# A recommender kernel in another order: K0 half rows between the attention's layers, rows weighed a chunk later, tile turns later, two accumulator pairs for the last tile

## The chip, the cores and the metric

The kernel runs on one NeuronCore of a Trainium2 chip. The metric is the device time of one execution in microseconds (us), lower is better; the time of a kernel is the median of its runs.

## The reference

1024 rows (B) are scored. Each has an item, two levels, an embedding and a history of 50 items. The parts that set the work:

```
target = item_table[item_id] + gelu(LN(item_emb @ mm_w + mm_b))
seq_emb = item_table[item_seq]                                   # 1024 x 50 x 128, gathered
x = concat([t, seq_emb, t - seq_emb, t * seq_emb])               # t is target, repeated
scores = relu(x @ aw1 + ab1) @ aw2 + ab2                         # masked, softmax over the 50
hist_feat = sum_s(weights * seq_emb)
sparse = [like, view, item, image, hist];  se = sparse * gate    # gate: a small net on the means
vids = se[:, :4] @ bil_W;  bil = vids_i * se_j  (10 products)
dnn_in = concat(se, bil)                                         # 1024 x 1920
for i in range(2): xc = dnn_in * (xc @ cross_K[i] + cross_bias[i]) + xc
h = gelu(LN(xc @ w1 + b1));  h = gelu(LN(h @ w2 + b2));  y = sigmoid(h @ w3 + b3)
```

`cross_K[i]` is 1920 x 1920 in f32.

## The kernel before

The rows are four tiles (`NT`) of 128. The history of a tile is five chunks (`CPT`) of ten items, so there are 20 chunks; the first five (tile 0) run alone, the other 15 (`n` from `FIRST` = 5) share TensorE (PE) with cross layer 0. The five engines run programs of their own, written out by hand, that wait on semaphores; each executes in program order, and so the order of the lines is the schedule.

**A chunk.** GpSimd (POOL) gathers ten times 128 rows into one of five `seq` buffers (`RING`) and waits for `s_slot`, which VectorE (DVE) raises when it has weighed the rows of the chunk five back. PE turns the ten blocks into `pT` (`chunk_turn`, L1253). ScalarE (ACT) copies `pT` to `s_t` (L621); DVE multiplies it by the target into `p_t` (`chunk_product`, L873). PE runs the first attention layer from both (`chunk_hidden`, L1273, into `pH`), DVE takes the relu (`chunk_relu`, L883, `act_h`), PE the scores (`chunk_scores`, L1289, into `pM`), DVE the running maximum (`chunk_max`, L892 to L899), ACT the exponentials (L625), and DVE weighs the ten rows into `hist` (`chunk_rows`, L905 to L913).

**The end of a tile.** DVE closes the softmax and begins the gate (`end_tile`, L942 to L959), ACT takes a tanh (`tile_gates`), DVE and ACT scale the fields of `dnn_in` in `x0b[t % 2]` (`x0_rows`, L968 to L983, and `x0_fields`), and PE turns them (`x0_turn`, L1361, L1362) through `pT` and `pM` to `x0T` and `lev_t` (`x0_out`, ACT L682, L683 and DVE L988, L859).

**Cross layer 0 (K0).** For each tile `cross_K[0]` comes twice by halves of its columns (1024 and 896, wide and narrow). A half is 13 units; a unit is one block of 128 rows of K against the tile's `x0T` (L1395, two matmuls in f32, shown as four), and the rows for the two levels come from a small `table` instead (L1391, built by L1343 and L1345). There are 104 units, 26 for each tile. A half is summed in `pA`, two PSUM banks; when it is complete, DVE multiplies it into `x0b` (`half_done`, L1011), PE turns the results by banks (`x1_turn`, L1373), and ACT and DVE split them (`x1_hi` L688, `x1_lo` L859). The next half can begin in `pA` only after `half_done`. The last 26 units (tile 3, from `SPLIT` = 78) run in fp32r with K split in a high and a low part: ACT writes the one (`split_k`, L704), DVE the other (L859), and PE does three matmuls for each bank (L1405 to L1407). SyncE (SP) loads K units by DMA into 12 slots, at the end into six, each when an earlier unit has been used.

**Cross layer 1** follows by 15 blocks of 128 columns (`block_rows`, L1486 to L1488), each split by ACT and DVE (`split_w`, L717 and L859). The first is loaded into `x0b[0]`, and SP issues that load behind the last K0 load. Then come `w1`, `w2` and `w3`.

In the loop over `n` PE's order before is: units (4, 3 or 4 of them), `chunk_hidden(n)`, `chunk_turn(n + 1)`, at most one unit, `chunk_scores(n)`. After a tile's last chunk (`n` = 9, 14) the turn of the tile stands behind the next chunk's hidden layer.

## Time and profile before

| | us |
|---|---|
| median of 3 runs | 612.98 (612.57, 612.98, 699.57) |
| the profiled execution | 609.22, span 607.4 |
| PE busy | 547.9 (90%) |
| DVE, POOL, ACT busy | 322.2, 202.4, 144.8 |
| bytes from HBM | 86.7 MB, 143 GB/s over the span |
| granted PE clock, mean | 0.917 |

All times of the trace are us from the span's start. A row of a timeline is: start, length, engine, source line, operation, written tile <- read tiles, partitions x elements, how many instructions are merged, and in brackets the idle time ahead with its releaser. The clock is a share of 2.4 GHz. PE has two levels, 1.2 and 2.4 GHz, so a mean of 0.94 says that 6% of the pulses were withheld, which is the low level for 12% of the stretch. In a row of windows each busy time is followed by the number of instructions; the last three numbers are the granted clock, the busy share of the 16 DMA engines and GB/s.

Lengths of the steps, at the full clock where they are PE's, read from the timeline between 98 and 230 us:

| step | us |
|---|---|
| PE: `chunk_turn`; `chunk_hidden`, half on `s_t`, half on `p_t`; `chunk_scores` | 1.1; 1.1, 1.2; 1.0 |
| PE: a wide, a narrow unit; `x1_turn`; `x0_turn` | 1.75, 1.53; 0.5; 1.9 |
| ACT: `s_t` copy; tanh of a gate; x1 high part; `x0T` copy | 1.23; 0.21; 0.59; 1.45 |
| DVE: relu; x1 low part; `chunk_rows`; `chunk_max`; `p_t` | 0.82; 0.69; 3.5; 0.9; 1.49 |
| DVE: `end_tile` with the reset; `x0_rows`; `half_done` | 2.4; 3.1; 1.2 |

The slices of the page (each 15.2 us), with PE's busy tenths and the clock:

```
PE   3497788999999979799999887799999999999997
PEclk9567569999986999869989998899999999999999
```

### The profile page before, as it was taken

The page shows a single profiled execution, that of the slowest core. Times are in us where ns is not written, and L with a number is a line of the kernel's source. Part 1 is how long each engine was busy: PE and PEld are TensorE (multiplying, and loading weights), DVE is VectorE, ACT ScalarE, POOL GpSimd, SP SyncE. Part 2 cuts the span into 40 slices and gives each one's busy share as a digit, 9 for nine tenths or more (in the row PEclk, how much of TensorE's full clock was granted, in tenths as well). Part 3 has the DMA queues.
Part 4 walks back from the last instruction along what each step waited for, and adds up shares of the span by engine and source line. Part 5 has one row for each costly group of instructions (what it writes and reads, how often), then busy time and mean ns, then how long its engine had stood idle before and what let it go on. Part 6 is the DMA issues. An engine that isn't in the chain of part 4 may idle for free.

```text
span 607.4 us, 6498 instructions
## 1 busy us (share of the span) xinstructions
PE 547.9 (90%) x2390; PEld 377.5 (62%) x2390; DVE 322.2 (53%) x744; ACT 144.8 (24%) x197; POOL 202.4 (33%) x219
## 2 busy tenths in 40 slices
PE   3497788999979999799999887799999999999997
PEld 2364534555646555455545566688888888888885
DVE  2366665357574456745564685543535454544234
ACT  2122104111122111121103373431313131312214
POOL 6777777777777777720000000000000000000011
PEclk9567569999986999869989998899999999999999
DMA  4961215766763776635455485734242424232100
GB/s 97 329 226 49 52 52 191 216 210 203 257 219 95 226 235 220 191 102 185 132 153 181 154 294 180 212 101 128 67 123 72 119 77 115 68 104 57 49 1 0
DMA packets 59006, 87.16 MB, mean 143 GB/s; under 512 B 9159, under 2 KB 39942, under 8 KB 58975
## 3 DMA queue, kind: packets, MB, share of 16 engines
q1 hardware_dynamic: 52447, 73.37, 38.0%
q0 software_dynamic: 6528, 13.38, 8.3%
q8 instruction: 19, 0.31, 0.2%
q14 instruction: 12, 0.10, 0.1%
HBM read 86.73 MB, written 0.00 MB: 143 GB/s over the span
## 4 chain that ended last, share of the span: by engine, by line
PE 75%; DVE 13%; ACT 3%; issue 3%; DMA 3%; POOL 2%; SPq 0%; POOLq 0%; DVEq 0%; ACTq 0%
PE pA L1395 17%; PE pA L1486 9%; PE pA L1487 9%; PE pA L1488 8%; PE pH L1273 6%; PE pM L1289 4%; PE pT L1253 4%; DVE hist L910 3%; PE pT L1528 2%; PE pT L1530 2%; PE pT L1529 2%; POOL seq L588 1%; DMA x0b<-in_L_rec_cross_K 1%; PE pT L1361 1%; DVE p_t L873 1%
## 5 line engine op out<-in xcount | busy, mean ns | idle before, releaser
L588 POOL DMA_INDIRECT seq<-in_L_rec_item_table,idx x200 | 193.3, 966 | 61.0 <-issue 60.7
L1395 PE MATMUL pA<-k_slot,x0T 128*128 128x512 f32 (+1 forms) x312 | 135.4, 584 | 0.0
L598 POOL TENSOR_TENSOR spread<-spread,minus_half 128x1 f32<-128x1 f32 x8 | 4.4, 550 | 335.1 <-DVE spread L1192 335.1
L1395 PEld LDWEIGHTS pA<-k_slot,x0T 128*128 128x128 f32 x312 | 59.6, 197 | 58.4 <-issue 51.8
L1486 PE MATMUL pA<-x,w_hi 128*128 128x512 f32 x225 | 88.7, 394 | 3.4 <-DVE x0b L1011 3.4
L1487 PE MATMUL pA<-x,w_hi 128*128 128x512 f32 x225 | 88.4, 393 | 0.0
L1488 PE MATMUL pA<-x,w_lo 128*128 128x512 f32 x225 | 88.3, 392 | 0.0
L717 ACT CAST w_hi<-w_raw 128x1920 fp32r<-128x1920 f32 (+1 forms) x19 | 32.8, 1726 | 127.6 <-PE pA L1488 108.2
L910 DVE SCALAR_TENSOR_TENSOR hist<-seq,exps,hist 128x128 f32<-128x128 f32 x200 | 54.5, 346 | 0.7
L1051 DVE SCALAR_TENSOR_TENSOR xf<-pA,vec,x0T 128x512 f32<-128x512 f32 x15 | 11.3, 750 | 77.4 <-PE pA L1488 77.4
L1486 PEld LDWEIGHTS pA<-x,w_hi 128*128 128x128 f32 x225 | 42.8, 190 | 12.7 <-DVE w_lo L859 3.8
L859 DVE TENSOR_TENSOR w_lo<-w_raw,w_hi 128x1920 fp32r<-128x1920 f32 (+1 forms) x19 | 38.9, 2047 | 19.9 <-ACT w_hi L717 19.9
L1487 PEld LDWEIGHTS pA<-x,w_hi 128*128 128x128 f32 x225 | 42.7, 190 | 8.8
L1488 PEld LDWEIGHTS pA<-x,w_lo 128*128 128x128 f32 x225 | 42.7, 190 | 8.8
L873 DVE TENSOR_TENSOR p_t<-pT,target 128x1280 f32<-128x1280 f32 x20 | 29.8, 1491 | 31.6 <-ACT s_t L621 30.8
L883 DVE TENSOR_TENSOR act_h<-pH,u_neg 128x640 f32<-128x640 f32 x20 | 16.5, 824 | 51.9 <-PE pH L1273 51.4
L1289 PEld LDWEIGHTS pM<-vec,act_h 128*128 128x128 f32 x200 | 27.5, 212 | 17.7 <-DVE act_h L883 10.0
L1253 PE MATMUL pT<-ident,seq 128*128 128x128 f32 x200 | 32.1, 320 | 6.7 <-DMA seq<-in_L_rec_item_table,idx 4.9
L621 ACT COPY s_t<-pT 128x1280 f32<-128x1280 f32 x20 | 24.5, 1225 | 54.0 <-PE pT L1253 53.9
L1289 PE MATMUL pM<-vec,act_h 128*128 128x2 f32 x200 | 27.6, 263 | 10.4 <-DVE act_h L883 7.8
L1273 PE MATMUL pH<-s_t,w_s 128*64 128x512 f32 (+1 forms) x160 | 30.7, 511 | 3.9 <-ACT s_t L621 3.9
L1253 PEld LDWEIGHTS pT<-ident,seq 128*128 128x128 f32 x200 | 28.3, 170 | 8.1 <-DMA seq<-in_L_rec_item_table,idx 5.7
(206 smaller groups left out, 663.2 us busy)
## 6 DMA issues: line engine op xcount, KB each, us to landing
k_slot<-in_L_rec_cross_K SPq DMA_DIRECT2D x54, 512.0 KB, 4.9
k_slot<-in_L_rec_cross_K SPq DMA_DIRECT2D x54, 448.0 KB, 4.4
w_raw<-in_L_rec_cross_K SPq DMA_DIRECT2D x14, 960.0 KB, 5.6
w_raw<-in_L_rec_w SPq DMA_DIRECT2D x5, 768.0 KB, 4.6
seq<-in_L_rec_item_table,idx POOLq DMA_INDIRECT x200, 2.6
x0b<-in_L_rec_cross_K SPq DMA_DIRECT2D x1, 960.0 KB, 8.6
w<-in_L_rec_w SPq DMA_DIRECT2D x1, 512.0 KB
emb<-in_r_item_emb_d SPq DMA_DIRECT2D x1, 256.0 KB, 2.9
```

What stands on the lines that cost most here:

```text
L588: nc.gpsimd.indirect_dma_start(seq[n % RING][:, q, :], None, items, bass.IndirectOffsetOnAxis(ap=idx[:, t, s0 + q:s0 + q + 1], axis=0))\
L717: nc.scalar.copy(w_hi[j][:, 0:width], raw[:, 0:width]).then_inc(s_wh, 1)
L859: return nc.vector.tensor_tensor(to, of, hi, ALU.subtract)
L873: nc.vector.tensor_tensor(p_t[:, :].rearrange("p (s b) -> p s b", b=P), pT[:, 0:CW * P].rearrange("p (s b) -> p s b", b=P), target[:, t * ...
L910: v.done(nc.vector.scalar_tensor_tensor(out=h[:, q % 2, :], in0=seq[n % RING][:, q, :], scalar=exps[:, q:q + 1], in1=h[:, q % 2, :], op0=A ...
L1253: ins = tr(pT[:, q * P:(q + 1) * P], seq[n % RING][:, q, :], ident[:, :])
L1273: ins = mm(pH[h * HID:(h + 1) * HID, s0 * P:(s0 + ns) * P], w[:, :], x[:, at:at + ns * P], start=(w is w_s), stop=(w is w_p))
L1289: ins = mm(pM[:, s:s + CH + 1:CH], act_h[:, s * P:(s + 1) * P], vec[:, R_AW2:R_AW2 + 2], start=True, stop=True)
L1395: ins = mm(accs[j], x0T[:, t, k, :], slots[slot_of(u)][:, j * BANK:j * BANK + acc_width(2 * h + j)], start=False, stop=(k == KT - 1))
L1486: mm(acc, hi, x1[:, :, 0, k, :], start=(k == 0), stop=False)
L1487: mm(acc, hi, x1[:, :, 1, k, :], start=False, stop=False)
L1488: ins = mm(acc, lo, x1[:, :, 0, k, :], start=False, stop=(k == KT - 1))
```

## The change

The arithmetic, the tiles and the loads are the same; the order and a few buffers change.

- Units. The fixed pattern `units_at`/`unit_between` is replaced by two tables: for chunks 4 to 19 `BETWEEN` units stand between `chunk_hidden(n)` and `chunk_scores(n)`, and `BEHIND` units behind `chunk_turn(n + 1)`. 61 units lie in the loop, 65 before; eight stand between the last scores and the last tile's turn, seven before.
- Rows. `chunk_rows(n - 1)` now stands in chunk `n`, ahead of `chunk_max(n)`; `end_tile` of tile `t` in the first chunk of tile `t + 1` behind those rows, and `x0_rows`, `x0_fields` in its second chunk.
- Tile turns. `x0_turn(1)` and `x0_turn(2)` move from chunks 10 and 15 to chunks 11 and 17, behind the first of the units between.
- DVE does `half_done` ahead of `chunk_max`, and `chunk_product(n + 1)` always behind it. `field_sums` are spread over chunks 6, 7 and 9.
- One of the table's four banks is summed between the scores of chunk 3 and the turn of chunk 4. ACT's copy of the table's first half stands behind the gate and the fields of tile 0.
- Last tile. Halves 5 and 7 are summed in `pH` (`half_acc`), so a half doesn't wait for the `half_done` ahead of it but for that of two back. In the loop over halves 6 and 7 `split_k(u + 3)` stands ahead of `x1_hi`/`x1_lo`, and `split_k(u + 5)` ahead of the second.
- The first block of layer 1 is split in two pieces, 7 and 8 blocks of 128 rows (`split_w0`, semaphores `s_wh0`, `s_wl0`), with `half_done(7)` between them on DVE; PE begins with the first piece. `b1_rows(3)`, which writes `pH`, moves behind the block.

```diff
+    BETWEEN = (0, 2, 2, 2, 3, 2, 2, 3, 3, 3, 3, 2, 2, 3, 3, 3)
+    BEHIND = (1, 1, 1, 1, 2, 2, 2, 2, 1, 1, 2, 2, 2, 2, 1, 0)
...
     def round_at(n):
+        at = n - FIRST - 4
+        return 2 * (at // 3) + at % 3 if at >= 0 and at % 3 < 2 else None
...
+        def half_acc(i):
+            return pH if i == 5 or i == 7 else pA
...
 @block.scalar
-            table_hi(0)
             tile_gates(0)
             x0_fields(0)
+            table_hi(0)
             table_hi(1)
...
+                if n % CPT == 0 and n > FIRST:
+                    tile_gates(n // CPT - 1)
                 if n + 1 < NC:
                     chunk_copy(n + 1)
                 chunk_exp(n)
-                if n % CPT == CPT - 1:
-                    tile_gates(n // CPT)
...
 @block.vector
             for n in range(FIRST, NC):
+                if n % CPT == 1 and n > FIRST + 1:
+                    x0_rows(n // CPT - 1)
                 chunk_relu(n)
...
+                if turn_at(n) is not None:
+                    x0_out(turn_at(n))
+                if n > FIRST:
+                    chunk_rows(n - 1)
+                if n % CPT == 0 and n > FIRST:
+                    end_tile(n // CPT - 1)
+                    start_tile(n)
...
+                if half_at(n) is not None:
+                    half_done(half_at(n))
                 chunk_max(n)
-                chunk_rows(n)
+                if n + 1 < NC:
+                    chunk_product(n + 1)
...
                 split_k(u + 2)
+                split_k(u + 3)
                 x1_lo(2 * i - 2)
-                split_k(u + 3)
                 split_k(u + 4)
+                split_k(u + 5)
                 x1_lo(2 * i - 1)
...
-            split_w(0)
+            split_w0(True)
             half_done(7)
+            split_w0(False)
...
 @block.tensor
+                if n + 2 == FIRST:
+                    table_bank(0, 0)
...
             for n in range(FIRST, NC):
-                for u in units_at(n):
-                    unit(u)
                 chunk_hidden(n)
...
+                first, *rest = units_between(n)
+                unit(first)
+                if turn_at(n) is not None:
+                    x0_turn(turn_at(n), n + 1, n)
+                for u in rest:
+                    unit(u)
+                chunk_scores(n)
+                if n + 1 < NC:
+                    chunk_turn(n + 1)
+                for u in units_behind(n):
+                    unit(u)
...
-            for t in range(NT):
+            for t in range(3):
                 b1_rows(t)
+            pe.wait_ge(s_wl0, 1)
+            block_rows(0, range(0, 4))
+            x1_turn(14, NC)
+            block_rows(0, range(4, 7))
             pe.wait_ge(s_wl, 1)
-            pe.wait_ge(s_x1l, 14)
-            pe.wait_ge(s_x1b, 15)
```

PE at the turn of tile 1, before: the last K0 unit of chunk 10, its hidden layer (`s_t`, `p_t`), the turn of the tile (`x0b`, `lev_b`), its scores (`act_h`), and the transposes of chunk 11 (`seq`).

```order
L1395 MATMUL pA<-k_slot,x0T 128x512
L1395 MATMUL pA<-k_slot,x0T 128x384
L1273 MATMUL pH<-s_t,w_s 64x512 x2
L1273 MATMUL pH<-s_t,w_s 64x128 x2
L1273 MATMUL pH<-p_t,w_p 64x512 x2
L1273 MATMUL pH<-p_t,w_p 64x128 x2
L1361 MATMUL pT<-ident,x0b 128x128 x12
L1361 MATMUL pM<-ident,x0b 128x128 x3
L1362 MATMUL pM<-ident,lev_b 128x128
L1289 MATMUL pM<-vec,act_h 128x2 x5
L1253 MATMUL pT<-ident,seq 128x128 x10
L1391 MATMUL pA<-table,lev_t 128x512 x2
```

PE at the turn of tile 1 in the changed kernel: the end of chunk 11's hidden layer, a unit, the turn, two units, its scores, the transposes of chunk 12 (line numbers here are those of the changed file).

```order
L1307 MATMUL pH<-p_t,w_p 64x128 x2
L1432 MATMUL pA<-k_slot,x0T 128x512
L1432 MATMUL pA<-k_slot,x0T 128x384
L1394 MATMUL pT<-ident,x0b 128x128 x12
L1394 MATMUL pM<-ident,x0b 128x128 x3
L1395 MATMUL pM<-ident,lev_b 128x128
L1432 MATMUL pA<-k_slot,x0T 128x512
L1432 MATMUL pA<-k_slot,x0T 128x384
L1432 MATMUL pA<-k_slot,x0T 128x512
L1432 MATMUL pA<-k_slot,x0T 128x384
L1324 MATMUL pM<-vec,act_h 128x2 x5
L1287 MATMUL pT<-ident,seq 128x128 x10
```

The turn has moved from chunk 10 to chunk 11, and a K0 unit (two rows of `k_slot`) now stands ahead of it and two behind it, where before hidden layer, turn, scores and transposes followed each other with nothing between.

DVE at the end of tile 1, before: the rows of chunk 9 (`hist<-seq`), the product of chunk 10 (`p_t`), and `end_tile` down to the gate's input.

```order
L910 SCALAR_TENSOR_TENSOR hist<-seq,exps,hist 128x128 x10
L913 SCALAR_TENSOR_TENSOR total<-total,exps,part_sum 128x1
L873 TENSOR_TENSOR p_t<-pT,target 128x1280
L942 RECIPROCAL total<-total 128x1
L943 TENSOR_TENSOR hist<-hist 128x128
L945 TENSOR_SCALAR hist<-hist,total 128x128
L947 TENSOR_REDUCE z_hist<-hist 128x1
L949 SCALAR_TENSOR_TENSOR squeeze<-gate_w,z_hist,pre 128x2
L953 TENSOR_SCALAR squeeze<-squeeze 128x2
L955 SCALAR_TENSOR_TENSOR gate_in<-gate_w,squeeze 128x5
L959 SCALAR_TENSOR_TENSOR gate_in<-gate_w,squeeze,gate_in 128x5
```

DVE at the same place in the changed kernel: in chunk 10 the relu, the low part of an x1 bank (`x`), the rows of chunk 9, and the first steps of `end_tile`.

```order
L907 TENSOR_TENSOR act_h<-pH,u_neg 128x640
L883 TENSOR_TENSOR x<-pM,x 128x512
L929 TENSOR_SCALAR hist<-hist,exps 128x256
L930 TENSOR_REDUCE part_sum<-exps 128x1
L934 SCALAR_TENSOR_TENSOR hist<-seq,exps,hist 128x128 x10
L937 SCALAR_TENSOR_TENSOR total<-total,exps,part_sum 128x1
L966 RECIPROCAL total<-total 128x1
L967 TENSOR_TENSOR hist<-hist 128x128
L969 TENSOR_SCALAR hist<-hist,total 128x128
L971 TENSOR_REDUCE z_hist<-hist 128x1
L973 SCALAR_TENSOR_TENSOR squeeze<-gate_w,z_hist,pre 128x2
L977 TENSOR_SCALAR squeeze<-squeeze 128x2
```

The rows of chunk 9 and `end_tile` now stand behind the relu of chunk 10. Behind them come the reset of the sums, `chunk_max(10)` and only then the product of chunk 11, and `x0_rows(1)` behind that product.

## Rows read from the trace of the kernel before

**Rows 1.** Windows of the core: busy us by engine, granted clock, DMA share, GB/s.

```profile
102.00:314.00 212.00, 199.92 (x896) 115.16 (x896) 121.84 (x363) 34.29 (x58) 122.20 (x128) 0.94 0.61 191
340.00:388.00 48.00, 40.51 (x178) 31.64 (x176) 31.80 (x32) 24.26 (x29) 0.00 (x0) 0.96 0.66 222
360.00:365.00 5.00, 3.72 (x17) 2.65 (x15) 4.49 (x5) 3.54 (x4) 0.00 (x0) 1.00 0.96 346
388.00:405.50 17.50, 14.07 (x55) 11.21 (x56) 6.63 (x6) 4.34 (x4) 0.00 (x0) 0.80 0.42 114
```

**Rows 2.** Waits of PE, 102 to 314 us: total, times, longest.

```profile
PE pT L1361 <- DVEq L983: 3.9, 1, 3.9
PE pT L1361 <- DVE x L859: 3.6, 1, 3.6
PE pM L1289 <- DVE lev_t L859: 2.7, 2, 1.3
...
PE pM L1289 <- DVE act_h L883: 1.3, 2, 0.9
PE pH L1273 <- DVE p_t L873: 0.7, 1, 0.7
```

**Rows 3.** Timeline of PE, 90 to 260 us: start, length, form, idle ahead.

```profile
110.56 1.30 PE L1273 MATMUL pH<-s_t,w_s 128*64 128x512 f32 x8
...
180.01 2.82 PE L1361 MATMUL pT<-ident,x0b 128*128 128x128 f32 x12 [3.85 <-DVEq L983]
...
187.16 2.38 PE L1253 MATMUL pT<-ident,seq 128*128 128x128 f32 x10
...
190.18 8.18 PE L1395 MATMUL pA<-k_slot,x0T 128*128 128x512 f32 x16
...
216.79 7.11 PE L1395 MATMUL pA<-k_slot,x0T 128*128 128x512 f32 x16
```

**Rows 4.** Timeline of all engines around the end of tile 1.

```profile
169.92 2.78 DVE L910 SCALAR_TENSOR_TENSOR hist<-seq,exps,hist 128x128 f32<-128x128 f32 x10
...
172.98 1.49 DVE L873 TENSOR_TENSOR p_t<-pT,target 128x1280 f32<-128x1280 f32 x1
...
178.78 1.13 DVE L979 SCALAR_TENSOR_TENSOR x0b<-fv,gate,x0b 128x128 f32<-128x128 f32 x4
```

**Rows 5.** Timeline of all engines, 56 to 126 us: first table bank, transposes of chunk 5.

```profile
85.50 1.12 PE L1343 MATMUL pA<-x0b,mark 1*128 1x512 f32 x2
...
86.55 3.68 PE L1345 MATMUL pA<-k_slot,cate_cols 128*128 128x512 f32 x4
...
102.02 1.29 PE L1253 MATMUL pT<-ident,seq 128*128 128x128 f32 x10 [1.79 <-ACT x0T L683]
...
103.34 1.23 ACT L621 COPY s_t<-pT 128x1280 f32<-128x1280 f32 x1 [1.47 <-PE pT L1253]
...
104.60 1.49 DVE L873 TENSOR_TENSOR p_t<-pT,target 128x1280 f32<-128x1280 f32 x1 [3.17 <-ACT s_t L621]
```

**Rows 6.** Waits of PE, 314 to 400 us.

```profile
PE pA L1405 <- DVE k_split L859: 5.7, 4, 1.5
PE pA L1486 <- DVE x0b L1011: 3.4, 1, 3.4
PE pA L1391 <- DVE x0b L1011: 1.8, 2, 1.5
PE pM L1373 <- DVE x L859: 1.6, 1, 1.6
```

**Rows 7.** Chain of work that ended last, from the load of cross layer 1 on.

```profile
379.18 8.57 DMA x0b<-in_L_rec_cross_K
387.77 1.81 ACT w_hi L717
389.61 2.16 DVE w_lo L859
```

**Rows 8.** Timeline of POOL, its last gather.

```profile
261.99 0.94 POOL L588 DMA_INDIRECT seq<-in_L_rec_item_table,idx  x1 [0.30 <-issue]
```

More of the change, by code:

```diff
@@ L1115, in _ @@
             for n in range(FIRST, NC):
-                ends, g = n % CPT == CPT - 1, n // CPT
-                if x0_at(n) is not None:
-                    x0_rows(x0_at(n))
+                if n % CPT == 1 and n > FIRST + 1:
+                    x0_rows(n // CPT - 1)
                 chunk_relu(n)
@@ L1462, in _ @@
+            unit(5 * KU + 5)
             pe.wait_ge(s_x0v, NT)
             x1_turn(8, NC)
[L1464 to L1465 removed]
+            unit(5 * KU + 6)
+            unit(5 * KU + 7)
             x1_turn(9, NC)
[L1467 removed]
+            for u in range(5 * KU + 8, 6 * KU):
                 unit(u)
```

188 lines of the change are left out of this document (91 added, 97 removed).

## Prediction

> **What bounds it now.** I read the page first: PE is busy for 90% of the span, no other engine for over 53%. Then the windows by stage. From 405 us on PE has no gap; the change touches nothing there. What it can win lies before. While the attention of tiles 1 to 3 shares PE with K0 (102 to 314 us), PE is busy for 199.9 of 212 us and its clock is 0.94; in the last tile's K0 (340 to 388) for 40.5 of 48 us at 0.96; around the first block of layer 1 (388 to 405.5) for 14.1 of 17.5 us at 0.80 [rows 1]. DVE and ACT have room in all of them.
>
> The list of PE's waits says what ends its gaps. In the first stage two gaps of 3.9 and 3.6 us stand ahead of a tile's turn (L1361), with 2.7 us in two ahead of the scores behind it; 1.3 us wait for a relu and 0.7 us for a `p_t` [rows 2]. The timeline shows what such a gap costs besides: behind the 3.85 us at 180.01 the transposes of a chunk take 2.38 us [rows 3] against 1.29 us elsewhere [rows 5], and eight f32 pairs of a K0 half (four units) 8.18 us against 7.11 [rows 3]. That is the low level of the clock, granted when PE has been idle. The reason for the gap stands on DVE: the rows of chunk 9 run to 172.7, the product to 174.5, then `end_tile` and `x0_rows` without a pause to 179.9 [rows 4], and the turn starts 0.1 us behind. All of it follows the scores of chunk 9, and PE has four units and one hidden layer to cover it.
>
> **The attention stage, part by part.** Gross, the gaps are 3.9 + 3.6 + 2.7 + 1.3 + 0.7 = 12.2 us [rows 2]. The withheld clock is 0.06 x 212 = 12.7 us [rows 1]; where PE is idle anyway it costs nothing, and if all of the 10.2 us of gaps at the tile ends lay at the low level, 5.1 us of it would be such. So 7.6 to 12.7 us; I take 10, as the two stretches behind the gaps look alike. Gross 22.2 us.
>
> The new order puts waits back. I walk chunk 10 from the end of its hidden layer (time 0), with the lengths of the table. PE: x1 turn 0.5, two narrow units 3.1, scores 1.0, transposes 1.1, so 5.7; two units behind, 8.8. DVE: relu 0.9 and the x1 low part to 2.0, rows of chunk 9 to 5.5, `end_tile` and reset to 7.9, maximum to 8.9. ACT has `tile_gates(1)` ahead of its copy of chunk 11, so it copies from 8.2 to 9.5, and the product runs from 9.5 to 11.0. PE waits 0.7 us for `s_t`, and 0.4 us for `p_t`. Then `x0_rows(1)` runs to 14.1, while PE ends the hidden layer at 12.3 and a unit at 13.8: 0.4 us ahead of the turn. The turn (1.9 us) is followed by two units (3.1), which cover the copies to `x0T` and the relu. So the gap of 5 us in a piece becomes three below 1 us, with work between. For tile 2 the rows are ready a chunk before its turn, so it has the first two only. Together 2.6 us.
>
> In chunks 11 and 17 `half_done` stands behind the rows of a chunk, and the next half's first matmul may wait for it. Nothing of before shows this pair in this stage; bounds are 0 and the 1.5 us of the longest such wait in the last tile [rows 6]. By the walk it is 0.5 us; two are 1.0. With one unit behind the transposes (chunks 4 to 7, 12, 13, 18, all wide): `p_t` ends at 106.09, 2.8 us behind the transposes [rows 5]; a unit (a quarter of 7.11) and the 1.1 us of the hidden layer's first half (1.30 us long with its drain [rows 3]) cover 2.85. So nothing to 0.2 us each, and 0.5 once in chunk 7, where `raw_products` and `field_sums` stand ahead of the product: 1.0 in all. New waits 4.6, rounded to 5. Net gain 17 (bounds: 22 with none, 8 if each new wait is three times as long).
>
> The four units that leave the loop are done behind it, so they neither cost nor gain. The eight units (13 us) ahead of the last tile's turn cover the chain of maximum, rows, `end_tile` and `x0_rows` (some 10.5 us) as seven did.
>
> **The table.** One bank takes 4.7 us there, 85.50 to 90.2, at the low clock [rows 5]. Ahead of chunk 4's transposes it holds them back by as much, of which little more than 1 us is covered, as DVE is then at the rows of chunk 3. In exchange the table behind chunk 4 is shorter by that bank, PE works longer without a gap and may be granted the full clock earlier. But then the turn of tile 0 waits for DVE's chain from the scores of chunk 4, and PE has 8.4 us of table for some 10 us of chain. ACT's table copy no longer stands ahead of the gate, which gives back 1.7 us of that chain. Sum zero; bounds a gain of 2, a loss of 4 if the 2 us of gap ahead of the turn with the 1.8 us behind it [rows 5] bring the low clock.
>
> **The last tile.** PE's waits are 5.7 us for K's low parts in four, 1.8 us for `half_done` in two, and 1.6 us for an x1 low part ahead of a turn [rows 6]. The 5.7 us arise as `split_k(u + 3)` stands behind an x1 part that needs a turn on PE, two units before its own unit; the change takes it ahead. The 1.8 us go with the second pair of accumulators. The 1.6 us go since `half_done(4)` and two more units stand ahead of the second x1 turn. Clock: 0.04 x 48 = 1.9 us [rows 1]. Gross 11.0. Against it: the first splits of half 6 come close behind `half_done(5)`, 0.5 us; and the loads. From unit 84 on 20 loads and the first block of layer 1, 10.6 MB, must come while PE does these units. At 222 GB/s, the mean of 340 to 388, that is 48 us, as long as the stretch is now; at 346 GB/s, with the DMA engines 96% busy [rows 1], 31 us. PE alone needs some 38 us. The engines are 66% busy now, so there is room for 38, but the wide units use 512 KB in 1.41 us, 370 GB/s, with six slots ahead to even it out. I put 1.5 us on it. Net 9.
>
> The Trainium skill (DMA: Bandwidth & Descriptors, Where 436 GB/s comes from) says that for loads from HBM a core's share of HBM binds, about 358 GB/s. This trace agrees as far as it goes (346 GB/s in its densest 5 us [rows 1]). By the page 10.6 MB would need an estimated 30 us, less than PE's, so the sum would stay; but a steady run of wide units would be held to 1.46 us each, some 0.5 us over half 6, of the size put above.
>
> **The first block of layer 1.** Its load is issued at 379.18, lands at 387.75, is split in 1.81 and 2.16 us [rows 7], and half 7's first bank of `half_done` stands ahead of the block: 3.4 us of gap [rows 6]. With 7 of 15 parts the splits take 1.85 us, not 3.97, and the block no longer waits for `half_done(7)`: 2.8 us earlier. The load's issue waits for the split of unit 97, which now has an x1 part more ahead of it: 0.8 us back. Clock: 0.20 x 17.5 = 3.5 us withheld [rows 1], half of it beside the gap: 1.5. Net 3.5, from 1 (low clock again) to 5.
>
> **Sum.** 17 + 0 + 9 + 3.5 = 29.5 us. The profiled execution took 609.2 us (span 607.4), so 579.7; the median is 3.8 above it, so **583.5**.
>
> **Rivals.**
> 1. *Half the loss at tile ends stays.* The copy behind the tanh and the product behind `end_tile` are a chain that grew by DVE's 2.4 us. If the gaps of chunks 10, 11, 15 are 2 us, the clock falls again as behind 3.85 us: 5 us of clock and 1.5 of gap for each of two tiles, 13 us. Against it: gaps below 1 us in this stage left the clock at full. 583.5 + 13 = 596.5.
> 2. *The last tile is bound by its loads.* For it: 346 GB/s at 96% busy is what PE's pace would ask for without rest [rows 1]. Then only the 1.6 us at the first x1 turn and 2 of the first block remain of 12.5: 592.5.
> 3. *The rings bind, so it doesn't bring what it says.* Rows weighed a chunk later free a `seq` buffer a chunk later. The last gather ends at 262.9 [rows 8]; new, PE wants chunk 19 at about 279. By the walk each buffer is free 7 to 12 us before POOL comes to it. If each of ten gathers waited 3 us, PE would be held some 12 us, and with the clock nearly all of the 17 are gone: 602.
> 4. *Slower.* A product that always comes behind `chunk_max`, which itself stands behind the rows, can come late in each of 15 chunks. DVE has 7.5 us of work in a chunk of some 12. It decides from 2 us of gap each: that is 30 us of gaps, the whole gain, and with clock low for a quarter of the stage (as in the first five chunks, which have such gaps) 25 more: 583.5 + 55 = 638.
> 5. *All new waits are hidden* and the table gains: 583.5 - 8 = 575.5.
>
> **How the numbers follow.** Forecast 0.61, rival 1 0.14, rival 2 0.12, rival 3 0.04, rival 4 0.04, rival 5 0.05. About 2% (12 us) is what this measurement can tell from no change: faster means below 600.7, slower above 625.2. Forecast, rivals 2 and 5 and 0.10 of rival 1 lie below: 0.88. The rest of rival 1 and rival 3 are within 2%: 0.08. Rival 4 is slower: 0.04. The range goes from 575 (rival 5) to 600 (rival 1 with a little more), and leaves out 0.12 above or below.
>
> **What would show it.** The windows of the attention stage from chunk 5's transposes to the last scores some 188 us long (212 - 17 - 7 for the four wide units that left) and a clock of 0.98 or more; no wait over 1.5 us ahead of a tile's turn; waits for `s_t` and `p_t` of some 4 us in all; the turn of tile 0 within 2 us of 98.3; POOL without a wait for a buffer; 38 to 41 us from the first fp32r unit to the last, DMA share near 0.8; the first block of layer 1 about 2 us behind the end of K0, not 4.6. Wrong would be: a clock below 0.96 in the stage, K loads as what ACT waits for, or a first tile that ends after 101 us.

## The result

| | before | after |
|---|---|---|
| median, shortest to longest run | 612.78 us (612.36 to 699.57, 4 runs) | 572.75 us (569.93 to 578.05, 4 runs) |
| ratio, 95% interval | | 0.9359 [0.9261, 0.9457]: faster |
| the profiled execution, span | 609.22, 607.4 | 575.22, 573.4 |
| mean PE clock of that execution | 0.917 | 0.942 |

One run of before was disturbed (699.57) and is left out of the ratio. The forecast was 583.5 us with a range of 575 to 600: the sign and the order of the parts came out, but the gain is 40.0 us, not 29.5, and 572.75 lies 2.3 us below the range.

The page of the changed kernel, busy times and slices (14.3 us each):

```profile
PE 533.8 (93%) x2390; PEld 366.8 (64%) x2390; DVE 322.0 (56%) x745; ACT 144.5 (25%) x198; POOL 203.0 (35%) x219
...
PE   3489588899999999999999999999999999999997
...
PEclk9556758999999999999999999999999999999999
```

DVE, ACT and POOL do what they did before (322.2, 144.8, 202.4). PE is busy for 14 us less with the same matmuls: the clock. Before, its slices behind the opening fell to 6 twice and to 8 five times; now there is none below 9 from the eighth slice on.

The windows of the changed kernel, cut where its stages end: attention with K0, the stretch from the last scores to the first fp32r unit, halves 6 and 7, the first block of layer 1.

```profile
107.00:291.20 184.20, 182.83 (x881) 103.13 (x881) 120.19 (x361) 33.51 (x58) 119.43 (x123) 1.00 0.67 204
291.20:320.70 29.50, 29.37 (x95) 15.58 (x96) 17.10 (x47) 9.59 (x16) 0.00 (x0) 1.00 0.65 223
320.70:356.30 35.60, 35.42 (x168) 29.15 (x167) 31.20 (x32) 24.42 (x28) 0.00 (x0) 1.00 0.86 284
356.30:371.50 15.20, 14.45 (x67) 11.18 (x65) 7.30 (x9) 4.69 (x6) 0.00 (x0) 1.00 0.50 135
```

Against [rows 1]: PE stands still for 1.4 us of the first window, where it was 12.1; the clock is 1.00 in all four, where it was 0.94, 0.96 and 0.80. The waits of PE from 100 us on:

```profile
PE pT L1287 <- ACT x0T L701: 1.8, 1, 1.8
...
PE pA L1521 <- DVE w_lo L883: 0.7, 1, 0.7
PE pA L1428 <- DVE x0b L1035: 0.7, 2, 0.4
PE pH L1307 <- DVE p_t L897: 0.5, 2, 0.2
...
PE pT L1394 <- DVEq L1007: 0.2, 1, 0.2
PE pH L1442 <- DVE k_split L883: 0.2, 1, 0.2
```

The first was there before [rows 5]; the lines left out belong to the program's end. What [rows 2] and [rows 6] listed, 24.7 us, has become 2.3 us (0.7 + 0.7 + 0.5 + 0.2 + 0.2).

Where the 34.0 us between the two profiled spans are (the stage borders read from the two timelines):

| stretch | before | after | difference |
|---|---|---|---|
| start to chunk 5's transposes | 102.0 | 107.0 | +5.0 |
| to the end of the last scores (65 units, 61 after) | 212.2 | 184.3 | -27.9 |
| to the first fp32r product (four wide units more after) | 27.2 | 30.2 | +3.0 |
| to the end of K0 | 46.6 | 36.9 | -9.7 |
| to the start of layer 1's first block | 4.5 | 1.6 | -2.9 |
| to the end | 214.9 | 213.4 | -1.5 |

The four wide units that changed sides are 7.0 us (1.75 each), so the second row is a gain of 20.9 and the third one of 4.0. The last two together are the 4.4 of the first block: from its start on, the first 13.0 us (392.5 to 405.5) became 11.5 (360.0 to 371.5), and the 201.5 us behind them are as long as before. Without the first row, which is the opening, the change took 39.0 us.

The end of tile 1 after the change, all engines:

```profile
161.94 1.17 PE L1324 MATMUL pM<-vec,act_h 128*128 128x2 f32 x10
...
172.05 2.77 DVE L934 SCALAR_TENSOR_TENSOR hist<-seq,exps,hist 128x128 f32<-128x128 f32 x10
...
175.16 3.17 PE L1432 MATMUL pA<-k_slot,x0T 128*128 128x512 f32 x8
...
177.10 0.21 ACT L677 ACTIVATE gate<-gate_in 128x5 f32<-128x5 f32 x1 [6.32 <-DVE gate_in L983]
...
177.22 1.21 ACT L639 COPY s_t<-pT 128x1280 f32<-128x1280 f32 x1
...
178.46 1.49 DVE L897 TENSOR_TENSOR p_t<-pT,target 128x1280 f32<-128x1280 f32 x1 [0.16 <-ACT s_t L639]
178.48 1.30 PE L1307 MATMUL pH<-s_t,w_s 128*64 128x512 f32 x8
...
180.00 1.30 PE L1307 MATMUL pH<-p_t,w_p 128*64 128x512 f32 x8 [0.23 <-DVE p_t L897]
...
181.23 1.77 PE L1432 MATMUL pA<-k_slot,x0T 128*128 128x512 f32 x4
181.80 1.14 DVE L1003 SCALAR_TENSOR_TENSOR x0b<-fv,gate,x0b 128x128 f32<-128x128 f32 x4
183.05 1.53 PE L1394 MATMUL pT<-ident,x0b 128*128 128x128 f32 x12
```

In [rows 4] the same chain on DVE ended at 179.91 and PE had waited 3.85 us for it [rows 3]. Here it ends at 182.94, and PE comes to the turn at 183.05 without a gap. Counted from the end of chunk 9's scores (166.7 before, 163.1 here), the chain has become longer, from 13.2 to 19.8 us, as the rows of chunk 9 and `end_tile` now stand in chunk 10. But PE's work up to the turn has grown from 9.5 to 19.9 us and covers it: all of chunk 10, the hidden layer of chunk 11 and seven units stand ahead of the turn, where there were the transposes and the hidden layer of chunk 10 and four units.

### The profile page after: what moved, and what is told of

It is laid out like the page before. It is cut to its first block, busy times and chain, and to the rows that moved or that the text cites. A ratio compares the mean times of both kernels' runs of the same rounds, so it can differ in the third digit from the quotient of the medians.

```text
span 573.4 us, 6496 instructions
## 1 busy us (share of the span) xinstructions
PE 533.8 (93%) x2390; PEld 366.8 (64%) x2390; DVE 322.0 (56%) x745; ACT 144.5 (25%) x198; POOL 203.0 (35%) x219
## 4 chain that ended last, share of the span: by engine, by line
PE 78%; DVE 11%; DMA 3%; POOL 3%; issue 2%; ACT 2%; SPq 0%; POOLq 0%; DVEq 0%
PE pA L1432 15%; PE pA L1521 9%; PE pA L1523 9%; PE pA L1522 9%; PE pH L1307 7%; PE pM L1324 4%; PE pT L1287 3%; PE pH L1432 3%; DVE hist L934 3%; PE pT L1563 2%; PE pT L1565 2%; PE pT L1564 2%; POOL seq L606 2%; DMA x0b<-in_L_rec_cross_K 1%; PE pM L1406 1%
## 5 line engine op out<-in xcount | busy, mean ns | idle before, releaser
L1432 PE MATMUL pA<-k_slot,x0T 128*128 128x512 f32 (+1 forms) x260 | 112.0, 573 | 0.0
L1432 PEld LDWEIGHTS pA<-k_slot,x0T 128*128 128x128 f32 x260 | 47.3, 190 | 44.7 <-issue 41.3
L883 DVE TENSOR_TENSOR w_lo<-w_raw,w_hi 128x1920 fp32r<-128x1920 f32 (+1 forms) x19 | 38.9, 2047 | 19.9 <-ACT w_hi L732 19.9
L1324 PEld LDWEIGHTS pM<-vec,act_h 128*128 128x128 f32 x200 | 28.0, 212 | 14.2 <-DVE act_h L907 8.1
L1287 PE MATMUL pT<-ident,seq 128*128 128x128 f32 x200 | 30.1, 306 | 6.7 <-DMA seq<-in_L_rec_item_table,idx 4.9
L883 DVE TENSOR_TENSOR k_split<-k_slot,k_split 128x1024 fp32r<-128x1024 f32 (+1 forms) x26 | 29.6, 1157 | 6.4 <-ACT k_split L722 3.6
L1307 PE MATMUL pH<-s_t,w_s 128*64 128x512 f32 (+1 forms) x160 | 29.3, 492 | 4.1 <-ACT s_t L639 3.9
```

The source lines that it names most:

```text
L883: return nc.vector.tensor_tensor(to, of, hi, ALU.subtract)
L1287: ins = tr(pT[:, q * P:(q + 1) * P], seq[n % RING][:, q, :], ident[:, :])
L1307: ins = mm(pH[h * HID:(h + 1) * HID, s0 * P:(s0 + ns) * P], w[:, :], x[:, at:at + ns * P], start=(w is w_s), stop=(w is w_p))
L1324: ins = mm(pM[:, s:s + CH + 1:CH], act_h[:, s * P:(s + 1) * P], vec[:, R_AW2:R_AW2 + 2], start=True, stop=True)
L1432: ins = mm(accs[j], x0T[:, t, k, :], slots[slot_of(u)][:, j * BANK:j * BANK + acc_width(2 * h + j)], start=False, stop=(k == KT - 1))
```

## The experiments

In each run the part from chunk 5's transposes to the end of the span is given too: it leaves out the opening, whose length varies from execution to execution (below). Before it is 505.4 us, after 466.4. The first four runs were made beside one set of runs of before (median 610.88, 11 runs), the next four beside a second (612.13, 6 runs), the last four beside a third (613.56, 11 runs). The last four runs were on another chip, and their before is 2.7 us longer than that of the first four, so a difference of medians across the sets is some us uncertain. The last column is that of the profiled execution. It is the better measure of a small edit: in the eight profiles whose attention stage is that of the changed kernel, the stage took 183.9 to 184.3 us. Differences of the stage below are against 184.1, the mean of the changed kernel's two profiles.

| run | median us | ratio to before [95%] | from chunk 5 to the end |
|---|---|---|---|
| again | 573.08 | 0.9345 [0.930, 0.939] | 465.8 |
| a_table_back | 573.13 | 0.9351 [0.9304, 0.9397] | 466.7 |
| a_tail_before | 588.65 | 0.9604 [0.9557, 0.9651] | 482.9 |
| b_tail_after | 597.35 | 0.9736 [0.9678, 0.9794] | 490.7 |
| a_rows_same | 578.80 | 0.9465 [0.940, 0.9531] | 472.0 |
| a_turns_early | 589.59 | 0.9629 [0.956, 0.9698] | 480.7 |
| a_gap4 | 576.16 | 0.9417 [0.938, 0.9453] | 470.5 |
| a_gap8 | 580.64 | 0.9504 [0.9463, 0.9545] | 472.9 |
| a_splitk_back | 581.48 | 0.9467 [0.9421, 0.9513] | 472.2 |
| a_acc_back | 578.33 | 0.9461 [0.9421, 0.9502] | 470.5 |
| a_w0_back | 576.54 | 0.9419 [0.9382, 0.9456] | 469.8 |
| a_open | 569.97 | 0.9312 [0.9277, 0.9347] | 466.4 |

### The whole change, cut in two

`again` is the changed kernel once more.

> The changed kernel itself, for its spread and for a second profile. Theory A (the 5.0 us by which chunk 5's transposes began later in the first profile, 107.0 against 102.0 us, are mostly the clock granted in the opening, as chunk 3's scores were already 4.2 us late there, ahead of anything that the change moves): the executions differ by 5 us or more, and one with a higher mean clock has all of the difference ahead of about 105 us, while the stretch from chunk 5's transposes to the last scores is 184 us again. Theory B (the change makes the opening late): chunk 3's scores begin near 76.7 us and chunk 5's transposes near 107 us each time.

The runs lie between 569.38 and 575.77 us. In its profile the stage took 183.9 us (184.3 in the first), but chunk 3's scores began at 75.17 and chunk 5's transposes at 108.22, so theory A's earlier opening didn't show here. It did in others: `a_gap8`, which differs from the changed kernel only in chunk 11, had chunk 3's scores at 73.02 and chunk 5's transposes at 103.62. So theory B, late each time, is out too.

`a_tail_before` has the last tile and the first block as before: everything in `pA`, the old order of splits, one piece, `half_done(4)` ahead of the last `x0_rows`.

```diff
-            return pH if i == 5 or i == 7 else pA
+            return pA
...
                 split_k(u + 2)
-                split_k(u + 3)
                 x1_lo(2 * i - 2)
+                split_k(u + 3)
...
-            x0_rows(NT - 1)
             half_done(4)
+            x0_rows(NT - 1)
...
-            pe.wait_ge(s_wl0, 1)
+            pe.wait_ge(s_wl, 1)
+            pe.wait_ge(s_x1b, 15)
```

> The changed kernel with the last tile as before: one accumulator pair, the old order of the splits, the first block of layer 1 split in one piece (half_done(4) stands ahead of x0_rows(3), as 61 units in the loop leave that half open). It prices the last tile's changes. The prediction's sum says 12.5 us for them, so 585. The first profile of the changed kernel says 9.7 for halves 6 and 7, 4.4 for the block and up to 2.3 ahead of them: 16, so 588 to 590. PE's waits for k_split near 5.7 us and the clock below 1.00 come back.

`b_tail_after` goes the other way: the kernel before with the changes of the last tile and of the first block alone.

```diff
+            return pH if i == 5 or i == 7 else pA
...
                 split_k(u + 2)
-                x1_lo(2 * i - 2)
                 split_k(u + 3)
+                x1_lo(2 * i - 2)
...
-            split_w(0)
+            split_w0(True)
             half_done(7)
+            split_w0(False)
```

> The kernel before with only the last tile's changes (second accumulator pair, order of the splits, two pieces of the first block). If the parts add up, it is faster than before by what the run without them loses, 14 to 16 us: 597 to 599. If the last tile's gain depends on the stage ahead of it (loads that are further ahead, for one), it is 8 us or less: 605.

The tail is worth 588.65 - 573.08 = 15.6 us on top of the rest, and 610.88 - 597.35 = 13.5 us by itself (14.3 without the longest of the six runs of `b_tail_after`, 601.31); the attention part is 610.88 - 588.65 = 22.2, or 597.35 - 573.08 = 24.3 us. The part behind the opening says the same: 16.8 and 14.7 us for the tail, 22.5 and 24.6 for the attention. Both times came out as expected for parts that add up (588 to 590, 597 to 599); the two prices of a part differ by some 2 us. In `b_tail_after` PE's waits in the attention stage are those of before, within 0.3 us:

```profile
PE pT L1381 <- DVEq L994: 3.6, 1, 3.6
PE pT L1381 <- DVE x L870: 3.6, 1, 3.6
PE pM L1309 <- DVE lev_t L870: 2.7, 2, 1.3
```

and in `a_tail_before` those of the last tile, with one more in front of the first block:

```profile
PE pA L1434 <- DVE k_split L881: 5.7, 4, 1.5
PE pA L1513 <- DVE x0b L1033: 3.6, 1, 3.6
PE pA L1420 <- DVE x0b L1033: 3.1, 5, 1.5
```

One wait of [rows 6] doesn't go with the tail: the 1.6 us for an x1 low part is still in `b_tail_after` and is gone in `a_tail_before`, which has the two more units ahead of the second x1 turn. It belongs to the attention part.

### The table bank

`a_table_back` puts the one bank that moved back behind chunk 4's scores.

```diff
-                if n + 2 == FIRST:
-                    table_bank(0, 0)
...
-            for h, j in ((0, 1), (1, 0), (1, 1)):
+            for h, j in ((0, 0), (0, 1), (1, 0), (1, 1)):
```

> The changed kernel with the table's first bank back behind the scores of chunk 4. Theory A (the moved bank gives and takes alike, and clock luck sets the rest): within 2 us of the changed kernel's median, 572.8; from chunk 3's scores to chunk 5's transposes 29 to 31 us. Theory B (the bank ahead of chunk 4's transposes costs its 4.7 us): 3 to 5 us faster than the changed kernel.

573.13 against 573.08 us: the moved bank is worth nothing that can be measured, as forecast. From chunk 3's scores to chunk 5's transposes the profile has 32.2 us, over the 29 to 31 expected; in the two profiles of the changed kernel it is 30.4 and 33.1, so this stretch scatters by more than the bank could change it.

### Rows and turns in the attention stage

`a_rows_same` weighs a chunk's rows in its own chunk again, behind the next product; the turns stay in chunks 11 and 17.

```diff
-                if n > FIRST:
-                    chunk_rows(n - 1)
-                if n % CPT == 0 and n > FIRST:
-                    end_tile(n // CPT - 1)
-                    start_tile(n)
...
                     chunk_product(n + 1)
-            chunk_rows(NC - 1)
-            end_tile(NT - 1)
+                chunk_rows(n)
+                if n % CPT == CPT - 1:
+                    end_tile(n // CPT)
+                    if n + 1 < NC:
+                        start_tile(n + 1)
```

> The changed kernel, but the rows of a chunk are weighed in their own chunk, behind the next chunk's product, and end_tile behind the rows of the tile's last chunk; the turns stay in chunks 11 and 17. Theory A (the later turns and the units around them do the work, not the late rows): 573 to 577; at the two tile ends the relu of the next chunk comes behind end_tile, so PE waits some 1.5 us twice ahead of scores. Theory B (the late rows are what keeps DVE free for the relu): waits for act_h in most chunks, 8 us or more slower, 581 and up.

It took 578.8 us, between what the two theories expected. PE's waits in the stage show where (105.5 to 300 us):

```profile
PE pM L1321 <- DVE x L882: 3.5, 3, 2.1
...
PE pT L1391 <- DVEq L1006: 2.3, 1, 2.3
```

The stage from chunk 5's transposes to the last scores is 189.7 us, 5.6 longer than in the changed kernel. The rows, 3.5 us on DVE, now stand between the product and `x0_rows` or the x1 low parts: PE waits 2.3 us at the turn of tile 1, and 2.1, 0.9 and 0.5 us ahead of scores. The turn of tile 2 doesn't wait. The waits for `act_h` in most chunks, theory B's sign, aren't there.

`a_turns_early` is that, with the turns in chunks 10 and 15 as before. `x0_rows` and `x0_fields` move with them, and the turn waits for the chunk's x1 low part again, as before.

```diff
-        t = half_at(n)
-        return (t + 1) // 2 if t is not None and t % 2 else None
+        return n // CPT - 1 if n > FIRST and n % CPT == 0 else None
```

> As the run with the rows in their own chunk, and the turns of tiles 1 and 2 are in chunks 10 and 15 again, with x0_rows ahead of those chunks' relu. Theory A (the turn's place was the cost of before): gaps of 5 to 6 us ahead of both turns come back, and with them the low clock behind them: 11 us of gaps and 5 us of clock for each, 590 to 597. Theory B (units between hide it wherever the turn stands): below 580.

```profile
PE pT L1390 <- DVE x L881: 11.4, 2, 6.0
```

589.59 us, just under the 590 to 597 of theory A, and a stage 14.2 us longer than in the changed kernel: 8.6 of it is the place of the turns, 5.6 that of the rows. The gaps are 6.0 and 5.4 us, as theory A had them, but the low clock behind them cost less than its 5 us each: PE was busy for 187.0 us in the stage, 182.9 in the changed kernel, so some 2 us each. In the stage the attention part gained 20.9 us, so some 6.7 belong to the rest of the order (units between the layers and behind the transposes, product behind the maximum), which wasn't tried apart. Another 2.4 us of the attention part lie behind the last scores: 27.2 us before to the first fp32r product, 31.8 with four more wide units (7.0) in `a_tail_before`.

### A gap by itself

`a_gap4` puts four fills of a spare tile, 2.4 us of DVE's time, ahead of `x0_rows(1)` in chunk 11; `a_gap8` eight, 4.8 us. Nothing else moves.

```diff
                 if n % CPT == 1 and n > FIRST + 1:
+                    for _ in range(4 if n == 11 else 0):
+                        v.wait()
+                        v.done(nc.vector.memset(p_spare[:, :], 0.0))
                     x0_rows(n // CPT - 1)
```

> The changed kernel with idle work on DVE (four memsets of a spare buffer) ahead of x0_rows in chunk 11, so that PE waits some 2.4 us ahead of the turn of tile 1; nothing is left out. Theory A (a gap costs its own length until it is long enough for the clock to fall): 2.4 us more, 575.5, and a clock of 1.00 from 184 to 200 us. Theory B (any such gap in this stage brings the low clock): 7 us more, 580.

> The same with eight memsets, so a gap of some 4.8 us ahead of the turn of tile 1. By both theories the clock falls, as behind the 3.85 us in the kernel before: 4.8 us of gap and 5 us of clock, 583. If the clock's loss was not caused by the gap, 4.8 us more, 578.

They give 576.16 and 580.64 us, each between its two theories. (By the runs alone `a_gap4` is hardly told from the changed kernel: its interval begins at 0.938 and that of `again` ends at 0.939.) The turn of tile 1 waits 2.5 and 5.3 us, until 183.53 and 184.74; the stage is 3.6 and 7.0 us longer than in the changed kernel. Around the gap's end and behind it (windows of 4 us, of `a_gap4`, then `a_gap8`, then the kernel before at its own gap of 3.85 us, which ends at 180.01):

```profile
183.00:187.00 4.00, 3.47 (x17) 3.02 (x18) 1.49 (x4) 0.54 (x2) 3.13 (x3) 0.68 0.43 148
187.00:191.00 4.00, 4.00 (x18) 2.45 (x17) 3.92 (x15) 1.06 (x1) 3.04 (x4) 0.90 0.42 107
191.00:195.00 4.00, 4.00 (x20) 2.56 (x20) 3.27 (x8) 1.34 (x2) 3.09 (x4) 1.00 0.78 258
```

```profile
183.00:187.00 4.00, 2.27 (x11) 2.27 (x12) 2.45 (x8) 0.45 (x2) 2.83 (x3) 0.50 0.20 51
187.00:191.00 4.00, 4.00 (x13) 2.54 (x12) 2.18 (x8) 1.61 (x2) 3.07 (x4) 0.73 0.19 49
191.00:195.00 4.00, 4.00 (x26) 3.13 (x25) 3.74 (x14) 0.96 (x1) 3.28 (x3) 1.00 0.82 252
```

```profile
180.00:184.00 4.00, 3.67 (x16) 3.27 (x16) 0.82 (x1) 0.27 (x2) 3.09 (x4) 0.50 0.15 39
184.00:188.00 4.00, 2.97 (x14) 3.00 (x15) 2.00 (x4) 1.33 (x1) 3.09 (x4) 0.50 0.23 58
188.00:192.00 4.00, 4.00 (x13) 2.78 (x12) 1.18 (x1) 1.23 (x1) 3.03 (x4) 0.50 0.19 50
192.00:196.00 4.00, 4.00 (x10) 1.75 (x9) 3.58 (x15) 0.21 (x1) 2.83 (x3) 0.94 0.53 158
```

In the changed order units follow the turn, and the clock is full again less than 8 us behind the gap's end. PE, with the same matmuls, was busy for 184.3 and 184.9 us in the stage, where it is 182.9 in the changed kernel, so the low clock cost some 1.4 and 2.0 us. Before, the turn was followed by a second gap (the 1.3 us for `lev_t` [rows 2]) with the scores behind it, and the clock stayed at the low level for 12 us, in which PE was busy for 10.6: some 5 us lost. So a gap of 3.85 us with its second gap cost some 10 us before, more than one of 5.3 us costs now. `a_turns_early` agrees: at the places of before, but with a unit behind the turn, its gaps of 6.0 and 5.4 us cost some 2 us of clock each. What stands behind the gap is the difference that shows; no run takes the second gap away by itself, so this is the likely cause and not a shown one.

The length of a gap alone doesn't say whether the clock falls. In `a_rows_same` the turn of tile 1 waits 2.3 us, until 184.23, with the same work behind it as in `a_gap4`, and the clock stays full; behind a gap of 2.1 us that ends at 252.28 it falls:

```profile
184.00:188.00 4.00, 3.77 (x22) 2.79 (x23) 1.79 (x4) 1.61 (x2) 3.09 (x4) 1.00 0.40 136
```

```profile
256.00:260.00 4.00, 4.00 (x11) 1.74 (x11) 3.96 (x12) 0.05 (x1) 3.09 (x4) 0.75 0.45 101
```

In the kernel before the low level came even behind a gap of 0.93 us, ahead of the last scores; PE had no other gap there:

```profile
312.94 1.28 PE L1289 MATMUL pM<-vec,act_h 128*128 128x2 f32 x10 [0.93 <-DVE act_h L883]
```

```profile
316.00:318.00 2.00, 2.00 (x4) 1.01 (x3) 2.00 (x9) 0.00 (x0) 0.00 (x0) 0.50 0.11 11
```

What decides it stays open.

### The last tile, part by part

`a_splitk_back` is the changed kernel with the old order of splits in halves 6 and 7:

```diff
                 split_k(u + 2)
-                split_k(u + 3)
                 x1_lo(2 * i - 2)
+                split_k(u + 3)
                 split_k(u + 4)
-                split_k(u + 5)
                 x1_lo(2 * i - 1)
```

> The changed kernel, with the splits of K0 in the last tile's two halves back in their old order: two of them ahead of a part of the rows for the block instead of none, so that the fourth split of a half is asked for late. Theory S (the four waits for a split and the low clock behind them were the larger part of the last tile's gain): TensorE waits for k_split about 5.7 us again in four places (before: 5.7, the change: 0.2), the halves take about 43 to 45 us instead of 37, and the time is 4 to 8 us above the changed kernel, 577 to 581. Rival L (the loads hold this stage, and the order of the splits only decides where TensorE waits): the waits come back, but others go, and the time is within 2 us of the changed kernel, 571 to 575.

`a_acc_back` puts halves 5 and 7 back in `pA`, and `half_done(4)` ahead of the last `x0_rows`:

```diff
-            return pH if i == 5 or i == 7 else pA
+            return pA
...
-            x0_rows(NT - 1)
             half_done(4)
+            x0_rows(NT - 1)
```

> The changed kernel, with the second half of the last tile back in the first accumulator pair, and the last pairs of rows for tile 4 back ahead of the last tile's product rows on VectorE. Theory S: TensorE waits about 1.8 us (the two waits for x0b of before) ahead of the last halves, and, since it then runs at a lower clock for a few microseconds, the time is 2 to 5 us above the changed kernel, 575 to 578. Rival L (the time between the halves is hidden by the loads): no more than 1 us, 572 to 574.

`a_w0_back` splits the first block of layer 1 in one piece:

```diff
-                nc.scalar.copy(w_hi[0][:, 0:W0], raw_of(0)[:, 0:W0]).then_inc(s_wh0, 1)
-                nc.scalar.copy(w_hi[0][:, W0:TILE], raw_of(0)[:, W0:TILE]).then_inc(s_wh, 1)
+                nc.scalar.copy(w_hi[0][:, 0:TILE], raw_of(0)[:, 0:TILE]).then_inc(s_wh, 1)
```

> The changed kernel, with the first weight block of layer 1 split in one piece, not in two. Theory S: TensorE stands still for 1.9 us more ahead of the block (high part 1.8 us and low part 2.2 us in one piece, 0.9 and 1.1 us in two) and starts it at a lower clock: from the end of K0 to the end of the block about 15.5 to 17.5 us instead of 13.3, and 2 to 4 us on the time, 575 to 577. Rival (the first block's load lands late, and the split in two pieces is hidden behind nothing but that load): within 1 us, 572 to 574, as if the piece in front of the gap didn't count.

All three are slower than the changed kernel: 581.48, 578.33 and 576.54 us, where theory S had 577 to 581, 575 to 578 and 575 to 577. The third is close: its interval begins at 0.9382 and that of `again` ends at 0.939, so there the profile and its wait decide. By the part from chunk 5 to the end, against the mean of 466.1 of the two profiles of the changed kernel, the order of the splits is worth 6.1 us, the accumulators 4.4 and the first block 3.7. Together that is 14.2, where `a_tail_before`, all three at once, shows 16.8. The waits of `a_splitk_back` for splits:

```profile
PE pA L1440 <- DVE k_split L882: 2.9, 2, 1.5
PE pH L1440 <- DVE k_split L882: 2.8, 2, 1.4
```

They are the 5.7 us of before, and the halves take 42.9 us against 36.9 (43 to 45 expected): the waits cost their length, and the low clock that theory S put behind them isn't there. Rival L expected other waits to go in exchange and they didn't: the loads don't hold this stage.

In `a_w0_back` the block waits, and then the clock is low:

```profile
PE pA L1519 <- DVE w_lo L882: 2.5, 1, 2.5
```

```profile
354.00:370.50 16.50, 14.01 (x59) 11.01 (x58) 5.87 (x6) 4.57 (x4) 0.00 (x0) 0.90 0.43 120
```

The 2.6 us that the whole is above the sum of its parts is, by the windows, again mostly clock. Windows of halves 6 and 7 in `a_splitk_back`, then of the halves and the block in `a_tail_before`:

```profile
321.20:363.00 41.80, 36.12 (x169) 28.88 (x168) 31.45 (x32) 24.05 (x28) 0.00 (x0) 1.00 0.73 242
```

```profile
319.80:365.50 45.70, 38.43 (x168) 30.38 (x169) 31.08 (x31) 23.98 (x27) 0.00 (x0) 0.96 0.65 217
365.50:384.00 18.50, 14.89 (x59) 11.61 (x59) 5.84 (x7) 4.57 (x4) 0.00 (x0) 0.82 0.40 109
```

Four gaps of up to 1.5 us left the clock at 1.00; with the 1.5 us between the halves beside them it fell to 0.96, and with 3.6 us ahead of the block to 0.82.

### A version that goes on

`a_open` weighs rows a chunk later in the opening too, makes the bias rows ahead of chunk 0, and has ACT copy ahead of the exponentials.

```diff
+            bias_rows()
             start_tile(0)
...
                 chunk_relu(n)
+                if n:
+                    chunk_rows(n - 1)
...
                 chunk_max(n)
-                chunk_rows(n)
...
-                if n == 1:
-                    bias_rows()
```

> A version meant to be faster than both kernels: the changed kernel, and in the first four chunks the rows are weighed one chunk later too (behind the next chunk's max against u), the bias rows are made ahead of chunk 0, and ScalarE copies the next chunk's turned rows before it takes the exponentials. The profile of the change shows what stands between a chunk's product and TensorE there: 2.41 us ahead of the p_t part of chunk 2, 2.64 us ahead of its scores (the bias rows, 3.1 us), 1.31 and 0.48 us in chunk 3, at a clock of 0.70. Theory O (the opening is a chain through VectorE): chunk 5's turning starts 4 to 9 us earlier than in the changed kernel (98 to 103 us instead of 105 to 108), and the time is 565 to 570. Rival G (the opening is set by the gathers, which land one chunk each 12.5 us, and by the two table halves at chunk 3's end): it starts at most 2 us earlier, and the time is 571 to 574.

569.97 us, ratio 0.9312 against 0.9345 for `again`; these two intervals overlap, so that it beats the changed kernel is likely, not shown. Theory O had 565 to 570 us and chunk 5's transposes between 98 and 103. Its profile shows the mechanism, though which of the three edits does it wasn't tried: the wait of 2.64 us ahead of chunk 2's scores is 0.93, as in the other chunks, and chunk 3's transposes now wait for their gather (0.86 us), no longer for the chunk ahead:

```profile
59.81 1.28 PE L1325 MATMUL pM<-vec,act_h 128*128 128x2 f32 x10 [0.93 <-DVE act_h L907]
61.95 1.31 PE L1288 MATMUL pT<-ident,seq 128*128 128x128 f32 x10 [0.86 <-DMA seq<-in_L_rec_item_table,idx]
...
100.94 0.30 PE L1288 MATMUL pT<-ident,seq 128*128 128x128 f32 x1 [1.79 <-ACT x0T L701]
```

Chunk 5's transposes start at 100.94, the earliest of all fourteen profiles (the changed kernel: 107.0 and 108.2), and from there to the end it takes the same 466.4 us.

## Where the prediction was wrong, and what it had right

The mechanism held: the waits that were named went, and the clock came back with them. The size failed, by three terms of the sum: the new waits of the attention stage (5 us, measured 1.2), the clock of the last tile (1.9, where PE was busy for 4.9 us less) and the last tile's costs (2.0, measured 0.2). Behind the opening the sum had 29.5 us, and the part from chunk 5's transposes to the end lost 39.0 (505.4 to 466.4), so 9.5 us are terms of the sum: 3.9 in the attention stage, 4.7 in the last tile, 0.9 in the first block. The median missed by 10.75 us; the other 1.3 are the longer opening of the changed kernel's profile (-5.0) and how the two profiled executions lie to their medians (before's 3.8 below, as the forecast took it, the changed kernel's 2.5 above).

- **The attention stage: forecast 17, measured 20.9.** The gross of 22.2 held. 12.2 us of gaps became 1.2, and with 11.0 of gaps gone 9.9 us of clock came back, where the step had 10. What failed is the term of the new waits: 5 us, measured 1.2. In chunk 10 the walk let the tanh wait for the reset of the sums and so put the copy of `s_t` and the product 0.5 us too late; the waits were 0.2 us and nothing ahead of the turn, not 1.5. The waits for `half_done` in chunks 11 and 17 are 0.7 us in two (forecast 1.0); of the 1.0 us for single units nothing can be seen. The stage was shorter than the 188 us and its waits fewer than the 4 us that were to show the forecast.
- **The table and the opening: forecast 0, no effect shown.** The profiled opening is 5.0 us longer, and the turn of tile 0 came at 103.26, not within 2 us of 98.3 and past the 101 us that were to speak against the forecast. But 4.15 us of the 5.0 were there at the scores of chunk 3 (72.51 before, 76.66 after), ahead of anything the change moves, and `a_table_back`, with the old order of the banks, begins chunk 5 at 105.33 and takes as long as the changed kernel. The medians say the same: taken as equally long behind the opening in every run, they leave an estimated 105.6 us for it before (612.78 - 1.8 - 505.4, 1.8 being what a time has over its span) and 104.8 after (572.75 - 1.8 - 466.1). A small effect isn't excluded, as the two profiles with the opening of before (102.0 and 102.3) are the two earliest of thirteen. As a sign that mark was a bad one: it measures the opening's clock.
- **The last tile: forecast 9, measured 13.7 (4.0 and 9.7).** The waits named are gone: the 5.7 us with the order of the splits (`a_splitk_back` has them back), the 1.8 with the second accumulators (`a_acc_back` has 1.5 us ahead of a half again), the 1.6 with the two units. Two terms were mis-sized. The clock, put at 1.9 us, was read in the window from 340 us only. From 314.2 to 341.4 us it was 0.94 too, behind the gap of 0.93 us shown above, of which the prediction said that gaps below 1 us left the clock full; over both stretches PE was busy for 4.9 us less after the change, the four wide units that changed sides left out. And the costs, 0.5 for the splits and 1.5 for the loads, measured 0.2: the loads ran at 284 GB/s with the DMA engines 86% busy while PE was busy for 35.42 of 35.60 us, and ACT had no wait for a K load.
- **The first block: forecast 3.5, measured 4.4.** PE's gap there is 0.75 us. Its load is now what comes last:

```profile
349.78 0.43 SPq L579 DMA_DIRECT2D x0b<-in_L_rec_cross_K  x1
...
357.89 0.94 ACT L738 CAST w_hi<-x0b 128x896 fp32r<-128x896 f32 x1 [2.19 <-DMA x0b<-in_L_rec_cross_K]
...
360.01 0.50 PE L1521 MATMUL pA<-x,w_hi 128*128 128x512 f32 x1 [0.75 <-DVE w_lo L883]
```

- **The rivals.** Rival 1 (clock lost at the tile ends again) needed gaps of 2 us in chunks 10, 11 and 15; there were 0.2. `a_gap4`, with a gap of 2.5 us, shows what it would have cost: 3.6 us for one tile, not the 6.5 put on it. Rival 2 (bound by loads) falls with 284 GB/s and no wait. The Trainium skill (DMA: Bandwidth & Descriptors, Where 436 GB/s comes from) puts a core's share of HBM at about 358 GB/s, by which the 10.6 MB would need an estimated 30 us; this trace agrees in that 36.9 us were enough, and no run here reached that rate for a whole stage. Rival 3 (the rings): POOL waited for a free `seq` buffer once, for 0.3 us. Rival 4 (late products): two waits for `p_t` in 15 chunks, 0.5 us together. Rival 5 (all new waits hidden, 575.5) was the nearest; of its two parts the waits were nearly true and for the table nothing shows. Its 8 us are one more than those two parts, 5 and 2.
- **The range.** Its low end was rival 5's time, and rival 5 gave back only the forecast's own costs. Nothing in it let a gross term be too small, such as the clock ahead of 340 us, or a cost outside the stage, such as the loads', be nothing. The profiled execution of before, 3.8 us under the median, had already shown how far one execution lies from another.

## What to carry to other kernels

Where one engine bounds a kernel and its clock follows its idle time, price a stall as its length plus the clock behind it, and read the clock in every stretch up to the next stage, not only in the one with the stall. Work that can run at any time (here the K0 units) belongs on both sides of a step that waits for a long chain, since it hides the chain ahead and, if a gap remains, seems to let the clock recover sooner behind it: gaps of 2.5 to 6.0 us cost 1.4 to 2 us of clock with units behind the turn, and one of 3.85 some 5 with a second gap behind it. When new waits are estimated by a walk through the order, the sum of many small ones needs a low bound near zero, and so does the range.

## What the runs showed of the hardware

- One gap of 2.5 us in a stage that is otherwise full was followed by the low level: 0.68 in the 4 us around and behind its end, 0.90 in the 4 behind them, then 1.00. A gap of 5.3 us gave 0.50, 0.73, 1.00. Beyond the gap that cost some 1.4 and 2.0 us.
- The length of a gap doesn't settle it. Behind one of 2.3 us at the same place the clock stayed at 1.00 (`a_rows_same`), behind one of 2.1 it fell, and behind one of 0.93 us in the kernel before it was 0.50 from 316 to 318 us; `b_tail_after` repeats the last, 0.50 in the same 2 us.
- Four gaps of 1.4 to 1.5 us spread over 43 us cost their length and nothing of the clock (1.00). With a fifth of 1.5 us between the halves (`a_tail_before`) it was 0.96.
- The opening's length is partly chance. In the thirteen profiles other than that of `a_open`, which run the same order up to chunk 3, the scores of chunk 3 start between 72.51 and 76.66 us, and chunk 5's transposes between 102.0 and 108.2. PE has gaps in each chunk there, and its clock varied between executions: between 60 and 100 us it was 0.59 in `a_turns_early` and 0.83 in `a_rows_same`. That may be most of the scatter of a kernel's runs (569.4 to 575.8 us in `again`), and is why the part behind the opening was the better measure of small edits: 465.8 and 466.4 us in the two profiles of one kernel.
- A load of 960 KB issued while the K loads ran took 8.08 us.
